# Experts' matrices centred and turned before attention, and the last layer's input turned uncentred

**Profile.** One profiled execution on the slowest core, in us unless ns is written; L12 is line 12 of the kernel. 1 busy time (PEld: TensorE's weight loads), 2 busy tenths in 40 slices (PEclk: granted clock), 3 DMA queues, 4 the chain that ended last, 5 costly groups with the idle time before them and its releaser, 6 DMA issues.

```text
span 633.5 us, 9779 instructions
## 1 busy us (share of the span) xinstructions
PE 620.6 (98%) x3118; PEld 511.7 (81%) x3118; DVE 414.5 (65%) x929; ACT 340.9 (54%) x710; POOL 293.6 (46%) x260
## 2 busy tenths in 40 slices
PE   6999999999999999999999999999999999999997
PEld 5886887888878878888888888888888888888874
DVE  6985617686765586487378468458548748837845
ACT  4375333333333487467457458458557746735832
POOL 2440101212216178467378378377566646734800
PEclk9999999999999999999999999999999999999999
DMA  8303000422200210120210202011022011001301
GB/s 305 127 3 132 1 33 35 133 81 85 72 28 2 70 64 1 67 66 1 66 38 28 66 0 66 14 52 66 0 66 66 0 66 66 0 0 35 67 1 68
DMA packets 22380, 33.84 MB, mean 53 GB/s; under 512 B 5856, under 2 KB 6288, under 8 KB 22360
## 3 DMA queue, kind: packets, MB, share of 16 engines
q1 hardware_dynamic: 22208, 33.45, 16.1%
q10 hardware_dynamic: 152, 0.13, 0.1%
HBM read 32.53 MB, written 1.05 MB: 53 GB/s over the span
## 4 chain that ended last, share of the span: by engine, by line
PE 95%; DVE 3%; ACT 1%; DMA 0%; issue 0%; ACTq 0%
PE bank L346 27%; PE bank L348 27%; PE bank L347 26%; PE bank L823 8%; PE bank L634 1%; PE bank L550 1%; PE bank L911 1%; PE bank L645 1%; DVE probT_lo L1674 1%; PE bank L585 1%; PE bank L656 1%; ACT prob L1247 0%; DVE neg_max L1662 0%; DMA ctx_raw<-in_ctx_dram 0%; PE bank L922 0%
## 5 line engine op out<-in xcount | busy, mean ns | idle before, releaser
L495 POOL TENSOR_TENSOR prob<-prob,exp_inv 128x512 f32<-128x512 f32 x128 | 132.8, 1041 | 77.4 <-DVE exp_inv L1669 77.4
L1247 ACT ACTIVATE prob<-bank,neg_bias 128x512 f32<-128x512 f32 x128 | 88.5, 691 | 58.4 <-DVE neg_bias L1664 58.0
L1674 DVE TENSOR_TENSOR probT_lo<-bank,probT_hi 128x512 fp32r<-128x512 f32 x128 | 87.1, 686 | 23.6 <-ACT probT_hi L1256 23.6
L1662 DVE TENSOR_REDUCE neg_max<-bank 128x1 f32<-128x512 f32 x128 | 87.3, 682 | 0.0
L1256 ACT CAST probT_hi<-bank 128x512 fp32r<-128x512 f32 x128 | 73.4, 587 | 20.7 <-PE bank L823 19.5
L823 PEld LDWEIGHTS bank<-ident,prob 128*128 128x128 f32 x512 | 59.5, 140 | 11.0 <-issue 1.9
L823 PE MATMUL bank<-ident,prob 128*128 128x128 f32 x512 | 67.0, 273 | 1.4 <-DVE probT_lo L1674 1.4
L1656 DVE SCALAR_TENSOR_TENSOR q_lo<-bank,bias_q,q_hi 128x512 fp32r<-128x512 f32 x32 | 24.0, 751 | 55.6 <-ACT q_hi L1232 55.6
L475 POOL TENSOR_TENSOR w_lo<-w_raw,w_hi 128x1024 fp32r<-128x1024 f32 x7 | 16.7, 2388 | 81.8 <-ACT w_hi L1192 81.8
L346 PE MATMUL bank<-k_hi,q_hi 128*128 128x512 f32 x128 | 54.1, 423 | 0.0
L1232 ACT ACTIVATE q_hi<-bank,bias_q 128x512 fp32r<-128x512 f32 x32 | 22.0, 689 | 57.3 <-PE bank L348 57.3
(11 more groups left out here) (203 smaller groups left out, 1405.4 us busy)
## 6 DMA issues: line engine op xcount, KB each, us to landing
wq_raw<-in_L_xattn_Wq_dram SPq DMA_DIRECT2D x32, 256.0 KB, 3.3
wo_raw<-in_L_xattn_Wo_dram SPq DMA_DIRECT2D x32, 256.0 KB, 3.3
w_raw<-in_L_ffn_w_dram SPq DMA_DIRECT2D x7, 512.0 KB, 3.5
w_raw<-in_L_ffn_w2t_dram SPq DMA_DIRECT2D x7, 512.0 KB, 3.4
wk_raw<-in_L_xattn_Wkv_dram SPq DMA_DIRECT2D x2, 1024.0 KB, 8.6
wv_raw<-in_L_xattn_Wkv_dram SPq DMA_DIRECT2D x4, 256.0 KB, 5.3
x<-in_x_dram SPq DMA_DIRECT2D x2, 512.0 KB, 7.7
ctx_raw<-in_ctx_dram SPq DMA_DIRECT2D x1, 1024.0 KB, 9.6
```

Source lines behind the costliest of these rows:

```text
L495: nc.gpsimd.tensor_tensor(prob[:, u % 4, :], prob[:, u % 4, :], exp_inv[:, u:u + 1].to_broadcast([P, CTX]), ALU.mult).then_inc(prob_made, 1)
L1247: nc.scalar.activation(prob[:, u % 4, :], s_bank(u), ACT.Exp, bias=neg_bias[:, u:u + 1], scale=SCALE, accum_out=exp_sum[:, u:u + 1]).then_ ...
L1662: nc.vector.tensor_reduce(neg_max[:, u:u + 1], s_bank(u), AX_X, ALU.max, negate=True).then_inc(nb_made, 1)
L1674: nc.vector.tensor_tensor(probT[quad % 2][1][:, :, j * P:(j + 1) * P], bank[2 + u % 2][:, :].rearrange("p (m n) -> p m n", m=MT), probT[qu ...
```

**Old kernel.**

| | before |
|---|---|
| median of 3 runs | 635.7 us (635.66 to 636.47) |
| the profiled execution's own time | 635.3 us |
| its span in the profile | 633.5 us |
| PE busy | 620.6 us, 98% |
| DVE busy | 414.5 us, 65% |
| ACT busy | 340.9 us, 54% |
| POOL busy | 293.6 us, 46% |
| granted TensorE clock | 0.999 of full |
| chain that ended last | PE 95%, DVE 3%, ACT 1% |

**Computes.**

```python
def _L1_ffn_ref(x, route_w, A, Bw):
    logits = jnp.einsum('bsd,ed->bse', x, route_w)
    topk_v, topk_idx = jax.lax.top_k(logits, 1)
    route_weight = jax.nn.one_hot(topk_idx[..., 0], E) * topk_v
    h = jnp.einsum('bsd,erd->bser', x, A)
    wh = route_weight[..., None] * h
    return jnp.einsum('bser,eor->bso', wh, Bw) * SCALING      # SCALING = 1
...
x = x + _L1_xattn_ref(_layernorm(x), ctx_4096, ...)
x = x + _L1_ffn_ref(_layernorm(x), L1_ffn_route_w, L1_ffn_A, L1_ffn_Bw)
```

**Patch.** The experts' matrices are loaded after the last chunk of the feed-forward layer (into memory that it has left). VectorE subtracts from each row of A and of the router its mean (`centre_experts`), TensorE turns them and B in front of attention (`expert_weights`), and ScalarE copies them to tiles of their own. At the end `x` itself is turned, without a subtraction of the row's mean; the mean goes only into ScalarE's sum of squares, as its bias. The inverse variance is computed ahead of the routing's other steps. The experts of tile 2 stand behind the last output product, and the additions of tiles 0 and 1 go from VectorE to ScalarE (a copy out of the bank) and GpSimd (the addition). The last output is added in two halves, ahead of tile 2's routing.

```diff
 # sync
+            sp.wait_ge(h_masked, CI * NCHUNK)
+            sp.dma_start(a_raw[:, :], a_in.rearrange("e r d -> (e r) d")).then_inc(ld_last, 16)
+            sp.dma_start(r_raw[:, :], route_in).then_inc(ld_last, 16)
+            for j in range(KD):
+                sp.dma_start(b_raw[:, j, :]...).then_inc(ld_last, 16)
...
-            sp.wait_ge(vs_lo, 2 * (NKV - 1))
-            sp.dma_start(a_raw...)   # the same loads, at the end
...
 # gpsimd, behind the last group
+            for t in range(2):
+                pool.wait_ge(y_copied, t + 1)
+                nc.gpsimd.tensor_tensor(x[:, t, :], x[:, t, :], y_last[:, t, :], ALU.add).then_inc(x_final_p, 1)
...
 # tensor
-            def last_weights():
-                pe.wait_ge(ld_last, 16 * (2 + KD))
-                pe.wait_ge(pT_lo, UNITS * NKV)
...
             def turn_tile(t):
                 for half in range(2):
-                    pe.wait_ge(xc_made, 2 * t + half + 1)
+                    pe.wait_ge(added, added_count(t, half))
...
-                        ins = nc.tensor.transpose(turned_half(t, half)[:, kk * P:(kk + 1) * P], xn_last[:, t, at:at + P], ident[:, :])
+                        ins = nc.tensor.transpose(turned_half(t, half)[:, kk * P:(kk + 1) * P], x[:, t, at:at + P], ident[:, :])
...
+            def expert_weights():
+                pe.wait_ge(ld_last, 16 * (2 + KD))
+                pe.wait_ge(kv_read, len(KV))
+                for j in range(KD):
+                    ins = nc.tensor.transpose(bank[1][:, j * P:(j + 1) * P], b_raw[:, j, :], ident[:, :])
+                ins.then_inc(bT_made, 1)
+                pe.wait_ge(ex_centred, 2)
+                for kk in range(KD):
+                    to = bank[2 + kk // 2][:, kk % 2 * (ER + EXP):(kk % 2 + 1) * (ER + EXP)]
+                    nc.tensor.transpose(to[:, 0:ER], a_raw[:, kk * P:(kk + 1) * P], ident[:, :])
+                    ins = nc.tensor.transpose(to[:, ER:ER + EXP], r_raw[:, kk * P:(kk + 1) * P], ident[0:EXP, 0:EXP])
+                    if kk % 2 == 1:
+                        ins.then_inc(raT_made, 1)
...
             def first_group_head():
                 project_q(0, 0)
+                pe.wait_ge(bT_read, 1)
                 project_q(0, 1)
...
             def last_group_end(g):
...
-                output(g, 0, True, range(2))
+                output(g, 0, True, range(1))
                 transpose_p(g, 14)
                 transpose_p(g, 15)
-                output(g, 0, True, range(2, G))
-                last_weights()
+                output(g, 0, True, range(1, G))
...
                 output(g, 3, True, range(2))
+                experts(1)
                 turn_tile(2)
-                experts(1)
                 layer_output(0)
-                experts(2)
                 output(g, 3, True, range(2, G))
                 turn_gated(1)
+                experts(2)
+                turn_tile(3)
+                experts(3)
                 turn_gated(2)
                 layer_output(1)
-                turn_tile(3)
-                experts(3)
                 layer_output(2)
                 turn_gated(3)
                 layer_output(3)
...
             for kk in range(KD):
                 x_transposed(1, kk)
+            expert_weights()
...
 # scalar
-                nc.scalar.activation(sq_out[:, :], xn_last[:, t, :], ACT.Square, accum_out=squares[:, t:t + 1]).then_inc(sq_made, 1)
+                nc.scalar.activation(sq_out[:, :], x[:, t, :], ACT.Square, bias=neg_mean[:, t:t + 1],
+                                     accum_out=squares[:, t:t + 1]).then_inc(sq_made, 1)
...
 # vector
+            def centre_experts():
+                dve.wait_ge(ld_last, 16 * (2 + KD))
+                for i, rows in enumerate((a_raw[:, :], r_raw[:, :])):
+                    n = rows.shape[0]
+                    nc.vector.bn_stats(ex_stats[0:n, i, :], rows).then_inc(ex_stated, 1)
+                    dve.wait_ge(ex_stated, 2 * i + 1)
+                    nc.vector.bn_aggr(ex_mean[0:n, i, :], ex_stats[0:n, i, :]).then_inc(ex_stated, 1)
+                    dve.wait_ge(ex_stated, 2 * i + 2)
+                    nc.vector.tensor_scalar(rows, rows, ex_mean[0:n, i, 0:1], None, ALU.subtract).then_inc(ex_centred, 1)
...
             def add_last_output(t):
-                nc.vector.tensor_tensor_reduce(out=x[:, t, :], ..., accum_out=tile_sum[:, t:t + 1]).then_inc(wo_added, 1)
-                for half in range(2):
-                    nc.vector.tensor_scalar(xn_last[:, t, cols], x[:, t, cols], float(DIM), tile_sum[:, t:t + 1],
-                                            ALU.mult, ALU.subtract).then_inc(xc_made, 1)
+                parts = 2 if t == TT - 1 else 1
+                for part in range(parts):
+                    nc.vector.tensor_tensor_reduce(out=x[:, t, cols], ..., accum_out=tile_sum[:, t + part:t + part + 1]).then_inc(added, 1)
+                dve.wait_ge(added, added_count(t, 1))
+                nc.vector.tensor_scalar(neg_mean[:, t:t + 1], tile_sum[:, t:t + 1], second, -1.0 / DIM,
+                                        ALU.add, ALU.mult).then_inc(mean_made, 1)
...
             query_biases(0)
+            centre_experts()
             for kk in range(KD):
                 x_low(1, kk)
...
             route(1)
+            add_last_output(3)
             route(2)
-            add_last_output(3)
-            for t in range(2):
-                last_addition(t)
             route(3)
-            for t in (2, 3):
-                last_addition(t)
+            last_addition(2)
+            last_addition(3)
```

More of the change, by code:

```diff
@@ L121, in xattn_ffn_kernel @@
         r_first = sbuf("r_first", [P, TT], F32)
-        tile_sum = sbuf("tile_sum", [P, TT], F32)
+        tile_sum = sbuf("tile_sum", [P, TT + 1], F32)
+        neg_mean = sbuf("neg_mean", [P, TT], F32)
+        raT = sbuf("raT", [P, KD, ER + EXP], F32)
+        bT = sbuf("bT", [P, DIM], F32)
+        ex_stats = sbuf("ex_stats", [P, 2, 6], F32)
+        ex_mean = sbuf("ex_mean", [P, 2, 2], F32)
         squares = sbuf("squares", [P, TT], F32)
@@ L184, in xattn_ffn_kernel @@
         h = work(98, "h", [P, CI, TOK], F32)
+        a_raw = work(92, "a_raw", [P, DIM], F32)
+        r_raw = work(94, "r_raw", [EXP, DIM], F32)
+        b_raw = work(96, "b_raw", [P, KD, ER], F32)
         q = work_pair(0, 8, "q", [P, G, TOK])
@@ L195, in xattn_ffn_kernel @@
         o = work_pair(88, 96, "o", [P, G, TOK])
-        xn_last = at(kst_at, "xn_last", [P, TT, DIM], F32)
+        y_last = at(kst_at, "y_last", [P, 2, DIM], F32)
         xT3 = at(kst_at + 8 * KB, "xT3", [P, TT, DIM], F32)
[L200 to L203, removed]
         whT = at(vst_at + 8 * KB, "whT", [P, TOK], F32)
         wh = at(vst_at + 10 * KB, "wh", [P, TT, ER], F32)
-        raT = at(vst_at + 12 * KB, "raT", [P, KD, ER + EXP], F32)
         sq_out = at(kst_at + 16 * KB, "sq_out", [P, DIM], F32)
@@ L238, in xattn_ffn_kernel @@
         raT_made, raT_read, bT_made, bT_read = sem("raT_made"), sem("raT_read"), sem("bT_made"), sem("bT_read")
-        xc_made, sq_made = sem("xc_made"), sem("sq_made")
+        added, mean_made, sq_made = sem("added"), sem("mean_made"), sem("sq_made")
+        ex_stated, ex_centred = sem("ex_stated"), sem("ex_centred")
+        y_copied, x_final_p = sem("y_copied"), sem("x_final_p")
         xT3_made, xT3_read, routed, gated = sem("xT3_made"), sem("xT3_read"), sem("routed"), sem("gated")
@@ L329, in turned_half @@
         def turned_half(t, half):
-            return (out_bank(t, True) if half == 0 else bank[2 + t % 2][:, :])[:, 0:DIM // 2]
+            return (bank[2 + t % 2][:, :] if half == 0 else out_bank(t, True))[:, 0:DIM // 2]
         def hidden(t):
@@ L336, in gated_turned, with added_count @@
             return out_bank(t, True)[:, 0:P]
+        def added_count(t, half):
+            return t + 1 if t < TT - 1 else TT + half
         def added_part(t):
@@ L408, in _ @@
                 chunk_weights(c)
+            sp.wait_ge(h_masked, CI * NCHUNK)
+            sp.dma_start(a_raw[:, :], a_in.rearrange("e r d -> (e r) d")).then_inc(ld_last, 16)
+            sp.dma_start(r_raw[:, :], route_in).then_inc(ld_last, 16)
+            for j in range(KD):
+                sp.dma_start(b_raw[:, j, :].rearrange("p (e r) -> p e r", e=EXP),
+                             bw_in[:, j * P:(j + 1) * P, :].rearrange("e p r -> p e r")).then_inc(ld_last, 16)
             sp.wait_ge(bo_added, TT)
@@ L420, in _ @@
             out_weights(NKV - 1)
-            sp.wait_ge(vs_lo, 2 * (NKV - 1))
[L423 to L429, removed]
+            for t in range(2):
+                sp.wait_ge(x_final_p, t + 1)
+                sp.dma_start(out_rows[:, t, :], x[:, t, :]).then_inc(stored, 16)
+            for i, t in enumerate((2, TT - 1)):
+                sp.wait_ge(x_final, i + 1)
                 cols = added_part(t)[0][1]
@@ L819, in transpose_p @@
                 else:
+                    if isinstance(g, int) and g == 0:
```

(64 more changed lines are left out.)

**Estimate beforehand.** The prediction took TensorE to bound the kernel, 98% of the span, so only waits or exposed chains could be won. Its terms, -2.4 + 1.9 - 1.9 = -2.4 us, gave 633.3 us, range 632.0 to 635.2.

**After the run.** About level: a run takes 0.35% less time than it did.

| | before | after |
|---|---|---|
| median (7 runs each) | 635.7 us | 633.48 us (633.18 to 633.98) |
| ratio | | 0.9965, 95% interval 0.9956 to 0.9974 |
| profiled execution's own time / span | 635.3 / 633.5 us | 633.89 / 632.1 us |
| PE busy | 620.6 us | 620.3 us |
| POOL busy | 293.6 us | 296.5 us |

The changed kernel is 0.35% faster, 2.2 us. The product work on TensorE is the same, so all of the gain is waiting that went. To see where, both traces are cut at the same five events: the start of the turning of `xn`, the first query product, the first output product of the last group, the first value product of its last quad, and the end of the last addition. These are the answers by windows, first before and then after (us; busy time and instructions of each engine, granted clock, DMA share, GB/s).

What follows compares the result with a forecast made beforehand.

Steps and rivals of the forecast that it cites:

- The turning of the experts' matrices leaves the last group's end: End of the last group: 2.05 us of TensorE work and about 0.4 us of waiting go, -2.4 us.
- The turning comes back in front of attention: Between the turning of xn and the first query product: 2.05 us return, at most 0.33 us hidden, +1.9 us.
- the way by which the time was to end on the other side: In front of attention: late centring or experts' loads make TensorE wait 2 to 3 us more, 636.3 us; slower: chance 0.08.
- The last tile: Last tile's chain, from its addition through experts to gated rows: 1.9 us less, under the sum of its separate gains.
- tile 2's experts stand where TensorE waits: Last tiles: tile 2's experts, 0.93 us, fill TensorE while VectorE adds tile 3.
- tile 3 is added ahead of tile 2's routing: Last tiles: adding tile 3 before tile 2's routing takes out about 0.4 us.
- the centring goes: Last tile: turning x itself takes out the centring, about 0.4 us ahead of the turning.
- two steps leave the last chain: Last tile's routing on VectorE: two reciprocal-side steps of 0.19 us leave the last chain.

**Why the prediction was right in its sum, and where its terms were off.**

The prediction gave 633.3 us (632.0 to 635.2); the median is 633.48 us, against 635.7 us before. The main cause of the gain is the new end: with the experts' matrices left at the end (and uncentred) and only the rest of the change made, the kernel took 634.06 us against 635.77 us, 1.7 us less. Its core is an order of the last tiles in which TensorE no longer stands waiting 0.33 us for VectorE's routing of tile 2 and 0.96 us for that of tile 3. With the matrices moved alone, and nothing else of the change, the kernel took 634.95 us, 0.8 us less. By the traces the two parts are worth 1.53 and 0.57 us, and their sum, 2.10 us, is close to the 2.07 us of the whole change; nothing shows that one depends on the other.

- **The turning of the experts' matrices leaves the last group's end, -2.4 us.** Measured -2.48 us. The turning took 2.04 us there (605.31 to 607.35), and TensorE had waited 0.44 us for the low part of `prob`: its last product ahead of the turning started at 604.64 us, and such products follow one another at 0.23 us. Moving the matrices alone took 2.13 us off, as most of the wait stayed. One more output part behind the last turnings of `prob`, measured with the matrices left at the end, took 0.47 us off, the wait. As forecast.
- **The turning comes back in front of attention, +1.9 us.** Measured +1.55 us, both in the full change and with the matrices moved alone: the term was 0.35 us too dear. The prediction let the turning hide in the 0.33 us for which TensorE stands idle ahead of the first query product, "the 2.05 us can hide no more than that". That gives 1.72 us, so 0.18 us of the 1.9 had no source. And the gap was mis-sized. The turnings of `xn` have a duration of 1.91 us, but the next turning starts 1.75 us behind their start (206.75 against 205.00), while the first query product came 2.23 us behind it before. The room was 2.23 - 1.75 = 0.48 us, and the matrices' turnings take 2.03 us. The idle time of a row of the profile starts at the modelled end of a pipelined matmul; the room for a product is the distance between starts. VectorE's centring, the way by which the time was to end on the other side, ended at 204.31 us, 2.9 us ahead of its use.
- **The last tile, -1.9 us.** The prediction named four gains: tile 2's experts stand where TensorE waits, tile 3 is added ahead of tile 2's routing, the centring goes, and two steps leave the last chain. Measured -1.83 us in all. The first two are shown. With tile 2's experts alone put back ahead of the last output's second half, the kernel took 634.76 us and 0.91 us of the 1.83 were lost (0.93 forecast). Tile 3's addition still started 16.25 us behind the first value product there, against 16.61 before, so adding it ahead of tile 2's routing gave 0.36 us (0.4 forecast). The third (0.4 forecast) is not shown. The way from tile 3's addition to its turning became 0.33 us shorter (1.17 to 0.84 us), but in neither kernel does TensorE wait there: before, it came to the turning at 625.13 from the output of tile 1, and the centred rows were just ready; after, at 623.30 from tile 2's experts. With the whole old order put back that way took 1.25 us, and 1.39 us with the additions back on VectorE as well, though nothing is centred in either. Whether a centring would cost time in the new order was not tried. The two steps taken out of the last chain, 0.38 us, gave only 0.16 us by the traces: VectorE is done with tile 3 at 626.84 us, but the outputs of tiles 1 and 2 hold TensorE to 627.06. The prediction had said that the terms would not add up for this reason.
- **The missing term: the stores, +0.66 us.** The prediction had nothing behind the last addition. Tile 1's rows now pass through ScalarE and GpSimd, whose addition of 1.27 us (0.68 us on VectorE before) starts at 627.07 us, so its store is issued at 628.37 us and four stores fall within 1.3 us. The span ends 2.81 us behind the last addition instead of 2.15. With tile 1's store left out it ends 2.20 us behind it; with all stores made but tile 1's issued at 627.41 us, 2.8 us ahead of the last, 2.17 us. The Trainium skill, "DMA: Bandwidth & Descriptors", section "Issuing engines are not separate DMA queues", says that transfers issued by different engines end up on the same 16 DMA engines and interleave; the trace agrees, as ScalarE's store took 2.4 us to land instead of 1.7 us though it is alone on its queue.

So two misses of opposite sign, 0.35 us too dear in front and 0.66 us too cheap at the end, nearly cancelled. That the sum came so close is luck to that extent; the places and signs of its three terms were right, and the first and third came within 0.1 us. What the shorter routing chain would be worth in the old order is not settled: with the whole order put back (634.96 us) GpSimd's addition stretched one of its steps, and with that addition back on VectorE (634.84 us) another wait of 0.42 us, of which the cause was not found, stood in its place.

**What to carry to other kernels.**

On an engine that is busy all the time, work moved from one place to another is worth only the wait that it leaves or fills: here 0.6 us for moving 2 us of turnings, and 0.9 us for one product of 0.93 us that was put where the engine waited for another. To know how much a gap hides, take the distance between the starts of the matmuls around it, not the idle time in the row. And when an addition goes to a slower engine because it is "off the path", follow it up to its store: what is late there meets the last stores, which are on it.

**What the runs showed of the hardware.**

- **A VectorE step held by GpSimd.** A `tensor_scalar` on 128x8 elements took 0.75 us instead of 0.29 us when it started inside a GpSimd `tensor_tensor`, and ended within 0.02 us of it (627.40 and 627.38 us); with the additions on VectorE it took 0.29 us again. The same step of tile 2, in the same execution, took 0.49 us and ended at 622.24 us, where GpSimd's other addition ended at 622.21. The `tensor_reduce` and the two-operand step ahead of it (0.16 and 0.23 us), inside the same GpSimd instruction, were not held. The Trainium skill, "SBUF — State Buffer", section "Who interferes with whom", says that a `tensor_scalar` can enter a mode that uses a port pair shared with GpSimd, that whoever comes second blocks until the other's instruction ends, and that a `tensor_reduce` never contends; the trace agrees.
- **The start differs from one execution to the next.** The turning of `xn` began between 203.86 and 206.13 us in the eight profiled executions, though nothing ahead of it was changed but one set of loads and VectorE's work of centring. In the changed kernel the 512-column matmuls of the first 12 us follow each other at 0.43 us until about 12.0 us, and at 0.23 us after that; with the matrices late the change of pace came at about 13.4 us, and before at about 10.8 us. The granted clock reads 1.00 in all of these stretches. With differences of 0.1 to 0.4% this start alone is as large as the effect, so stretches between equal events are the better measure.
